# Edge harmonics copied in memory chunk by chunk and read in long runs, and the second layer's bias written by ScalarE

### What does this kernel compute?

```python
q = (x @ Wq).reshape(n, H, 16)                       # H = 8
x_dst = x[edge_dst]                                  # [E, 64]
wk = relu(edge_attr_64 @ k_w1 + k_b1) @ k_w2 + k_b2  # [E, 128], wv alike
acc = sum_s sh[:, s:s+1] * (x_dst @ C[:, s, :])      # S = 9 harmonics, C [64, 9, 128]
k, v = acc_k * wk, acc_v * wv
attn = einsum('ehd,ehd->eh', q[edge_src], k)
alpha = segment_softmax(attn, edge_src)
upd = segment_sum(v * alpha, edge_src) @ W_out
y = layernorm(x + batchnorm(x @ W_self + upd))
out = layernorm(y + mlp3(concat(segment_mean(edge_attr_64, dst), y)))
```

### What was edited?

The harmonics, which lie in memory as nine rows over all edges, are copied in memory to an array `shc` in which a chunk's nine rows of 512 lie one behind the other, the five even ones first. Eight chunks are copied at a time, three chunks ahead of their first use. A chunk's harmonics are then read as one run of 2560 and one of 2048 elements (10 KB and 8 KB) for each partition, where before they were five and four runs of 2 KB.

The bias is broadcast to all partitions once (`b2w`). For each chunk ScalarE writes it into the two banks of the second layer, after it has copied out the weights before; TensorE's three matmuls of a tile add onto it, none with `start=True`, and the first of four is gone. Two matmuls ahead of the loop open the banks.

```diff
@@ gnn_kernel @@
+    shc = dram("shc", (NC, S * CH), fp32)
...
-        b2hl = eb("b2hl", [P, KV], f32r)
-        ones = eb("ones", [P, P], f32r)
+        b2w = eb("b2w", [P, KV])
...
+        load, sh_laid = sem("load"), sem("sh_laid")
+
+        def lay_harmonics(sp, at):
+
+            of = shc[bass.ds(at, UN), :].rearrange("c (s n) -> c s n", s=S)
+            rows_of = shT[:, bass.ds(at * CH, UN * CH)].rearrange("s (c n) -> c s n", c=UN)
+            sp.dma_start(of[:, 0:ST, :], rows_of[:, 0:S:2, :]).then_inc(sh_laid, 16)
+            sp.dma_start(of[:, ST:S, :], rows_of[:, 1:S:2, :]).then_inc(sh_laid, 16)
+
...
                     sp.dma_start(wq[:, :], Wq).then_inc(wq_in, 16)
+                    lay_harmonics(sp, 0)
...
-                    b2_row = b2.rearrange("(a o) k -> a (o k)", a=1)
-                    sp.dma_start(b2t[0:1, :], b2_row).then_inc(weights_in, 16)
-                    sp.dma_start(b2t[32:33, :], b2_row).then_inc(weights_in, 16)
+                    sp.dma_start(b2t[:, :], b2.rearrange("o k -> (o k)").partition_broadcast(P)).then_inc(weights_in, 16)
...
+                    v.tensor_copy(b2w[:, 0:O].rearrange("p (h d) -> p h d", h=H),
+                                  b2t[:, :].rearrange("p (d h k) -> p k h d", h=H, k=2)[:, 0, :, :])
+                    v.tensor_copy(b2w[:, O:KV], b2t[:, :].rearrange("p (o k) -> p k o", k=2)[:, 1, :])
...
+            w_opened, bias_laid = sem("w_opened"), sem("bias_laid")
...
-                        at = bass.ds(c.value() * CH, CH)
-                        by_d = lambda a: a.unsqueeze(0).broadcast_to([D, a.shape[0], CH])
-                        sp.dma_start(shb[0:D, s, :, :], by_d(shT[0:S:2, at])).then_inc(sh_in[s], 16)
-                        sp.dma_start(shb[D:P, s, 0:ST - 1, :], by_d(shT[1:S:2, at])).then_inc(sh_in[s], 16)
+                        if c.r % UN == 0:
+                            sp.wait_ge(sh_laid, 32 * c.turn(UN) + 32)
+                            sp.sem_inc(sp_passed, 1)
+                        if (c.r + 3) % UN == 0 and (c + 3).there():
+                            lay_harmonics(sp, (c + 3).value())
+                        row = bass.ds(c.value(), 1)
+                        line = lambda a: a.rearrange("p j n -> p (j n)").unsqueeze(1)
+                        sp.dma_start(line(shb[0:D, s, :, :]), shc[row, 0:ST * CH].partition_broadcast(D)).then_inc(sh_in[s], 16)
+                        sp.dma_start(line(shb[D:P, s, 0:ST - 1, :]),
+                                     shc[row, ST * CH:S * CH].partition_broadcast(D)).then_inc(sh_in[s], 16)
...
+                    def lay_bias():
+
+                        f(wb, b2w[:, :].unsqueeze(1).broadcast_to([P, TC, KV]), ACT.Copy).then_inc(bias_laid, 1)
...
                             z_first_part(c, 1)
+                        if t.there() and c.there():
+                            act.wait_ge(ww_done, t.value() + 1)
+                            lay_bias()
                         if b.there():
...
                     act.wait_ge(lastd_in, 16)
+                    act.wait_ge(w_opened, 1)
+                    lay_bias()
                     steps(act, step)
...
                     def edge_weights(c):
                         pe.wait_ge(hidlo_done, c.value() + 1)
-                        if c.old(1):
-                            pe.wait_ge(ww_done, c.value())
+                        pe.wait_ge(bias_laid, c.value() + 1)
+                        onto = dict(start=False, skip_group_check=True)
                         for k in range(TC):
                             e = slice(k * P, (k + 1) * P)
-                            mm(wb[:, k, :], ones[:, :], b2hl[:, :], start=True, stop=False)
-                            mm(wb[:, k, :], hidhi[:, e], w2hi[:, :], start=False, stop=False)
-                            mm(wb[:, k, :], hidlo[:, e], w2hi[:, :], start=False, stop=False)
-                            last = mm(wb[:, k, :], hidhi[:, e], w2lo[:, :], start=False, stop=True)
+                            mm(wb[:, k, :], hidhi[:, e], w2hi[:, :], stop=False, **onto)
+                            mm(wb[:, k, :], hidlo[:, e], w2hi[:, :], stop=False, **onto)
+                            last = mm(wb[:, k, :], hidhi[:, e], w2lo[:, :], stop=True, **onto)
                         last.then_inc(w_full, 1)
 
...
+                    for b in (4, 5):
+                        last = mm(banks[b], w2hi[:, 0:P], chi[:, 0:2, :], start=True, stop=True)
+                    last.then_inc(w_opened, 1)
                     steps(pe, step)
```

More of the change, by code:

```diff
@@ L164, in eb @@
             return edges.enter_context(nc.sbuf_tensor(name, shape, dt))
-        load = sem("load")
+        load, sh_laid = sem("load"), sem("sh_laid")
[4 more added lines that the diff above has]
+            sp.dma_start(of[:, ST:S, :], rows_of[:, 1:S:2, :]).then_inc(sh_laid, 16)
         pool_passed, sp_passed, act_passed = sem("pool_passed"), sem("sp_passed"), sem("act_passed")
@@ L178, in gnn_kernel @@
             b2t = ps("b2t", [P, KV])
-            b2p = ps("b2p", [P, KV])
-            b2h = ps("b2h", [P, KV], f32r)
-            onesf = ps("onesf", [P, P])
             xq = ps("xq", [D, G, CH])
@@ L204, in gnn_kernel @@
             w_split, neg_made, tables_stored, tiles_in = sem("w_split"), sem("neg_made"), sem("tables_stored"), sem("tiles_in")
-            padded_made, rank_made = sem("padded_made"), sem("rank_made")
+            rank_made = sem("rank_made")
             q_made, q_copied, first_found = sem("q_made"), sem("q_copied"), sem("first_found")
@@ L220, in _ @@
                                  allow_slow_non_contiguous=True).then_inc(tiles_in, 16)
-                    sp.wait_ge(w2_zero, 3)
+                    sp.wait_ge(w2_zero, 2)
                     sp.dma_start(w2[0:D, 0:O], Wk2).then_inc(weights_in, 16)
@@ L308, in _ @@
                     v.memset(w2[:, :], 0.0).then_inc(w2_zero, 1)
-                    v.memset(b2t[:, :], 0.0).then_inc(w2_zero, 1)
                     v.memset(w1[:, :, :], 0.0).then_inc(w2_zero, 1)
@@ L317, in _ @@
                                   wq[:, :].rearrange("p (d h) -> p h d", h=H)).then_inc(wq_made, 1)
-                    v.memset(onesf[:, :], 0.0).then_inc(padded_made, 1)
                     v.memset(epsc[:, :], EPS)
[L320 to L324, removed]
                     dve.wait_ge(nodes_made, 2)
@@ L332, in _ @@
                     v.tensor_scalar(neg[:, :], same[:, :], 1.0, BIG, ALU.subtract, ALU.mult).then_inc(neg_made, 1)
[L334 to L337, removed]
+                    dve.wait_ge(weights_in, 16 * 6)
+                    v.tensor_copy(b2w[:, 0:O].rearrange("p (h d) -> p h d", h=H),
+                                  b2t[:, :].rearrange("p (d h k) -> p k h d", h=H, k=2)[:, 0, :, :])
+                    v.tensor_copy(b2w[:, O:KV], b2t[:, :].rearrange("p (o k) -> p k o", k=2)[:, 1, :])
                     by_head = lambda a: a.rearrange("p j (h d) -> p j h d", h=H)
@@ L344, in _ @@
                     v.tensor_copy(w2hv[:, :, O:KV], w2v[:, :, O:KV]).then_inc(w_split, 1)
[L345 to L348, removed]
+                    dve.wait_ge(w_split, 4)
                     v.tensor_tensor(by_head(clo[:, :, 0:O]), to_head(ctp[:, :, 0:O]), by_head(chi[:, :, 0:O].bitcast(fp32)), ALU.subtract)
@@ L352, in _ @@
                     v.tensor_tensor(w2lv[:, :, O:KV], w2v[:, :, O:KV], w2hv[:, :, O:KV].bitcast(fp32), ALU.subtract)
-                    v.tensor_tensor(b2hl[32:33, :], b2p[32:33, :], b2h[32:33, :].bitcast(fp32), ALU.subtract)
                     dve.wait_ge(tiles_in, 32)
```

### Where does the old version spend its time?

One profiled execution on the slowest core, in us unless ns is written; L12 is line 12 of the kernel. 1 busy time (PEld: TensorE's weight loads), 2 busy tenths in 40 slices (PEclk: granted clock), 3 DMA queues, 4 the chain that ended last, 5 costly groups with the idle time before them and its releaser, 6 DMA issues. The chain is left out here.

```text
span 4933.6 us, 115249 instructions
## 1 busy us (share of the span) xinstructions
PE 4682.7 (95%) x35555; PEld 4427.9 (90%) x35555; DVE 4055.8 (82%) x5047; ACT 3264.3 (66%) x6486; POOL 3620.1 (73%) x3494
## 2 busy tenths in 40 slices
PE   7999999999999999999999999999999999998256
PEld 6999999999999999999999999999999999998144
DVE  5888888888888888888888888888888888886335
ACT  2576666677666667776666677666667766666136
POOL 3777777777777777777777777777777777775370
PEclk9999999999999999999999999999999999999578
DMA  8899999999999999999999999999999999997230
GB/s 218 195 217 218 215 215 219 216 216 216 218 216 216 217 217 216 216 218 216 215 218 216 217 215 219 215 216 217 216 217 217 218 215 214 219 217 158 93 79 27
DMA packets 679344, 1003.24 MB, mean 203 GB/s; under 512 B 105939, under 2 KB 364053, under 8 KB 679045
## 3 DMA queue, kind: packets, MB, share of 16 engines
q1 hardware_dynamic: 560740, 750.71, 68.3%
q0 software_dynamic: 112960, 242.16, 21.2%
q10 hardware_dynamic: 5600, 9.83, 0.7%
HBM read 823.43 MB, written 178.93 MB: 203 GB/s over the span
## 5 line engine op out<-in xcount | busy, mean ns | idle before, releaser
L838 PE MATMUL psum<-chi,zhi 128*128 128x256 f32 x7840 | 2190.7, 286 | 0.0
L545 POOL DMA_INDIRECT gq<-qtab,idxs x1568 | 1836.5, 1171 | 477.8 <-issue 477.5
L841 PE MATMUL psum<-clo,zhi 128*128 128x256 f32 x7840 | 2114.7, 279 | 0.0
L540 POOL DMA_INDIRECT gx<-in_xg,idxs x1568 | 1490.9, 951 | 464.7 <-issue 448.0
L840 PE MATMUL psum<-chi,zlo 128*128 128x256 f32 x6272 | 1747.6, 279 | 0.0
L696 DVE TENSOR_TENSOR z<-psum,shb 128x1536 f32<-128x1536 f32 (+1 forms) x784 | 1132.7, 1486 | 424.9 <-PE psum L810 424.9
L838 PEld LDWEIGHTS psum<-chi,zhi 128*128 128x128 f32 x7840 | 1472.7, 188 | 1.9 <-issue 1.9
L841 PEld LDWEIGHTS psum<-clo,zhi 128*128 128x128 f32 x7840 | 1471.8, 188 | 0.0
L840 PEld LDWEIGHTS psum<-chi,zlo 128*128 128x128 f32 x6272 | 1178.3, 188 | 2.0 <-issue 2.0
L619 ACT ACTIVATE ot<-psum 128x400 f32<-128x400 f32 x784 | 400.1, 510 | 940.5 <-PE psum L868 939.2
L590 ACT ACTIVATE zhi<-z 128x1536 fp32r<-128x1536 f32 (+1 forms) x784 | 1008.2, 1286 | 1.9 <-DVE z L696 1.9
(11 more groups left out here) (220 smaller groups left out, 6051.4 us busy)
## 6 DMA issues: line engine op xcount, KB each, us to landing
shb<-in_shT SPq DMA_DIRECT2D x392, 640.0 KB
shb<-in_shT SPq DMA_DIRECT2D x392, 512.0 KB
rows<-ot SPq DMA_DIRECT2D x392, 416.0 KB
e<-in_eT SPq DMA_DIRECT2D x392, 128.0 KB
drow<-rankd SPq DMA_DIRECT2D x392, 128.0 KB
gx<-in_xg,idxs POOLq DMA_INDIRECT x1568
gq<-qtab,idxs POOLq DMA_INDIRECT x1568
qtab<-qs ACTq DMA_DIRECT2D x25, 256.0 KB, 5.4
```

The costliest lines, as they stand in the source:

```text
L540: nc.gpsimd.indirect_dma_start(out=gx[:, s, k, :], out_offset=None, in_=xg[:, :], in_offset=bass.IndirectOffsetOnAxis(ap=ids[:, k:k + 1], ...
L545: nc.gpsimd.indirect_dma_start(out=gq[:, s, k, :], out_offset=None, in_=qtab[:, :], in_offset=bass.IndirectOffsetOnAxis(ap=ids[:, TC + k:T ...
L838: mm(tpb[:, k, :], zhi[:, s, j, e], chi[:, j, :], start=(j == 0), stop=False)
L841: last = mm(tpb[:, k, :], zhi[:, s, j, e], clo[:, j, :], start=False, stop=(j == ST - 1))
```

### What were the times without the change?

| | |
|---|---|
| measured time | 4931.65 us, median of 3 (4928.43 to 4933.62) |
| profiled execution, span | 4933.6 us |
| TensorE busy | 4682.7 us (95%) |
| VectorE busy | 4055.8 us (82%) |
| ScalarE busy | 3264.3 us (66%) |
| GpSimd busy | 3620.1 us (73%) |
| DMA | 1003.24 MB in 679,344 packets, mean 203 GB/s |

### Faster or slower?

Change in run time: +4.2%.

The changed kernel takes 5140.78 us (median of 4, 5138.89 to 5144.06) against 4931.36 us before: a ratio of 1.0422, 95% interval 1.0409 to 1.0435. It is slower by 209 us. The forecast was 4758 us, with a range of 4738 to 4840.

The account below looks back on a forecast made before the run. The prediction took TensorE to bound the edge loop, with longer harmonics runs relieving the DMA engines. 4932 - 184 for the bias matmuls + 10 for waits and start = 4758 us, range 4738 to 4840.

Parts of the forecast that it names:

- 184 us of TensorE's time: Edge loop: dropping four bias matmuls per chunk, 0.1175 us each over 392 chunks, saves 184 us on the bounding engine.
- less about 10: Allowance of 10 us, added to the forecast time, for waits that the change leaves and for the start.
- the step by which neither ScalarE nor VectorE should end a wait of TensorE: Edge loop: ScalarE would need 8.96 and VectorE 9.89 of a 10.89 us chunk, so neither should hold up TensorE.
- 10.89 us per chunk: Edge loop: forecast chunk time on TensorE without the four bias matmuls, down from 11.36 us.
- room for the bias write: ScalarE, each chunk: a 128x1024 write to PSUM, priced at 1.02 us, brings its busy time to 8.96 of 10.89 us.
- a floor near 4790 us: DMA engines: about 11.0 us of transfers per chunk would limit the gain to 140 us unless longer harmonics runs cost less.
- The forecast of the other side: Long runs delay gathers and row stores, harmonics land late; at 11.6 us of transfers per chunk, about 5026 us; slower 0.08.

### Why was the prediction wrong?

The change was forecast to save 184 us of TensorE's time, less about 10, and to end at 4758 us. It took 5140.8 us, 209 us more than before (4931.4). Step by step:

**The main cause: ScalarE's code is fetched again in every turn of its loop.** A turn is eight chunks. The prediction let the bias write cost only its busy time on ScalarE, for which there was room, and put the cost of the added code at nothing. One activation per chunk makes eight instructions per turn of the loop (311 where they were 303), and twelve more stand ahead of it. In the changed kernel the trace shows five packets of 8 KB on an instruction queue in each turn of the loop, in the kernel before none; three of them come one after another, about 2.5 us apart, behind the jump back, while ScalarE executes nothing for 7.1 us in the mean (6.6 to 8.3). TensorE waited for ScalarE 41 times in 3900 us, once in each turn, 244 us in all: the step by which neither ScalarE nor VectorE should end a wait of TensorE failed on ScalarE, through its code and not through its work. TensorE's busy time fell from 1000 to 934 us in 1000, and its granted clock from 1.00 to 0.96 of full speed in the mean. The same changed kernel with 64 harmless instructions put once ahead of the loop had none of these packets and took 4922.25 us: 218.5 us, more than the whole loss of 209, hang on where the code stands. The kernel before, with 32 such instructions ahead of its loop and nothing else changed, had the packets and took 5218 us (one run) instead of 4932. So with either length of the loop, where it stands decides whether it stalls.

The numbers fit a block of 128 instructions and a loop that may touch three blocks but not four. Within a turn of the changed kernel the fourth and fifth fetch fall in the median at its 51st and 178th instruction, 127 apart, which puts the loop's start some 78 instructions into a block. The kernel before starts its loop twelve instructions earlier, at 66. The kernel before with its loop moved (the 32 added instructions count 31 in the trace) gives the same from its own trace: three of its fetches fall at the 29th, 161st and 289th instruction of a turn, where a start at 97 puts the edges of blocks at 31, 159 and 287. Start plus length is then 66 + 303 = 369 for the kernel before (no fetches), 78 + 311 = 389 for the changed one (fetches), 14 + 311 = 325 for the changed one moved by 64 (none; 78 + 64 is 14 in the next block) and 97 + 303 = 400 for the one before moved (fetches): three blocks end at 384. The offset is inferred from the fetch times to a few instructions, and the edge itself was not swept. That position decides is shown (4922 us against 5141, and 5218 against 4932); the blocks and the limit of three are the author's estimate from these four loops.

**The next limit was GpSimd, and it was left out.** The prediction looked at VectorE, ScalarE and the DMA engines as the next limit. GpSimd's row of 781 us in 1000 went unread. It was no room: after each gather come 0.3 us which count as idle, with "issue" as what ended them, so that a gather takes at least 1.24 us from start to start (0.94 and 0.30), and the idle and busy time of GpSimd add up to the whole span, in the kernel before as in the one without the stall. So TensorE and GpSimd were both full in the kernel before, and relieving one of them could not shorten the loop. With the stall removed (the changed kernel with 64 instructions put ahead of ScalarE's loop), TensorE waited for gathered node rows 31 times in 3900 us, up to 4.7 us, and a turn of eight chunks took 90.75 us, as before the change (90.83). This took back nearly all of the gain: 4922 us instead of 4932, 0.21% faster (0.11 to 0.30%). With seven gathers per chunk instead of eight (the query rows of one tile in four left out) that kernel took 4761 us, TensorE was busy in all of the 1000 us from 2000, and GpSimd at last had waits for others.

**The gain on TensorE was sized nearly rightly.** Of sixteen matmuls of the second layer twelve are left, and the four were priced at the distance of two starts (0.1175 us) and not at the 0.28 us of their rows. The forecast was 10.89 us per chunk, 0.47 less than before; with the stall and the limit of the gathers both away, a chunk took 10.955 us, 0.40 less than the 11.35 of the kernel before. This step of the sum came near, the sum did not.

**ScalarE has room for the bias write, as forecast.** A write of 128x1024 took 1.04 us (1.02 forecast), and in the kernel with neither the stall nor the gather limit (the one with seven gathers, a turn of 87.64 us) ScalarE was busy 811 of 1000 us, and TensorE's matmuls waited for it 13 us in 3900.

**The DMA engines were no limit.** The prediction read a share of 0.97 as 11.0 us of transfers per chunk, and so as a floor near 4790 us, unless the long runs helped. The long runs alone lowered the share from 0.97 to 0.93 and left the time at 0.9999 (0.9989 to 1.0009). With the bias write and the old 2 KB runs, at a share of 0.98 and the code moved, the kernel took 4919.3 us, the same as with the long runs. A share near 1 did not mean that anyone waited.

**The forecast of the other side named the wrong thing.** It had the long runs delay the transfers behind them. The long runs alone cost nothing (4930.1 us). In the changed kernel the row stores landed 3.4 us after their issue in the median, 6.6 at most, and no wait of VectorE for harmonics stands in the trace.

### What carries over to other kernels?

Before a few instructions are added to a loop of an engine, count the instructions that it has (here the loops of 303 and 311 both stalled in one place and not in another), and after it look at the packets of kind "instruction": a few hundred of them (here 250 where there were 22) and a wait "issue" once per turn, as here, point to code that is fetched anew, and some instructions put ahead of the loop can cost or save more than the change (here 286 us lost with 32, 218.5 saved with 64, where the change took 209). For the next limit, add an engine's idle time that is put down to "issue" to its busy time: here GpSimd, busy 78% of the loop, hardly ever waited for anybody and was full. A full DMA share shows no limit by itself (here 0.98 cost no time against 0.95). Even a wait that ends on a transfer need not be the DMA engines': here TensorE waited for gathered rows, and it was GpSimd that could not issue the gathers faster.

### What did the runs show of the hardware?

- The jump back with the fetches held ScalarE up for 7.1 us in the mean in the changed kernel, where three fetches of 8 KB come in a row behind it, and for 5.7 us in the kernel before with its loop moved, where two do and the last of the turn falls some 14 instructions ahead of the jump. Without the fetches the next instruction came 0.25 us behind the jump. Each packet took only some 0.5 us on its DMA engine. A turn of the changed kernel took 95.66 us with the fetches and 90.75 without, one of the kernel before 97.23 and 90.83. TensorE idled with it, and its granted clock fell to 0.50 of full speed, so that the mean of the 10 us from 2120 of the changed kernel was 0.69.
- GpSimd's gathers stretch beside some VectorE instructions. A gather has a least time of 0.94 us; beside the products that read PSUM it keeps it, and beside subtractions that read two tiles of SBUF it was about twice as long, 2.46 us at most. From the changed kernel with 64 instructions put ahead of ScalarE's loop, GpSimd's timeline and then VectorE's:

```profile
2051.19 1.12 POOL L545 DMA_INDIRECT gq<-qtab,idxs  x1 [0.30 <-issue]
2052.61 1.97 POOL L545 DMA_INDIRECT gq<-qtab,idxs  x1 [0.30 <-issue]
```

```profile
2049.08 1.21 DVE L707 TENSOR_TENSOR z<-psum,shb 128x1024 f32<-128x1024 f32 x1
...
2052.01 2.35 DVE L732 TENSOR_TENSOR zlo<-z,zhi 128x1536 fp32r<-128x1536 f32 x2
2054.39 0.69 DVE L741 TENSOR_TENSOR zhi<-z,zhi 64x512 fp32r<-64x512 f32 x1
```

The gather that began beside the `zlo` pair lasted 1.97 us. In that kernel, from 500 to 4400 us, 323 gathers overlapped `zlo` twice and the subtraction behind it, with a median of 1.96 us; 668 that overlapped only products from PSUM had a median of 0.94 and took 0.96 at most. What holds the gathers up the runs do not show, and a VectorE without these reads was not tried. The lengthening of gathers comes to some 8 us of a 90.75 us turn; 64 gathers at 1.24 us are 79 us, and the two further gathers (`grow`) and the copies of indices some 4 more.
- Runs of 10 and 8 KB instead of 2 KB cut the DMA engines' time for reading the harmonics from 36.1 to 32.8 ms, summed over all their packets: 9%. The copies in memory are not counted in it.
